# Seven q products of a linear-attention stage, held back to its end

**Trace summary.** One profiled execution on the slowest core, in us unless ns is written; L12 is line 12 of the kernel. 1 busy time (PEld: TensorE's weight loads), 2 busy tenths in 40 slices (PEclk: granted clock), 3 DMA queues, 4 the chain that ended last, 5 costly groups with the idle time before them and its releaser, 6 DMA issues.

```text
span 741.7 us, 15435 instructions; the slowest of 8 cores (736.5 to 741.7 us)
## 1 busy us (share of the span) xinstructions
PE 685.4 (92%) x4145; PEld 542.3 (73%) x4145; DVE 575.7 (78%) x951; ACT 459.5 (62%) x1099; POOL 254.9 (34%) x332
## 2 busy tenths in 40 slices
PE   4599999999968999999789999999977999999993
PEld 3588888889857989989678888888853455555551
DVE  5989999999147777777644599989967789999952
ACT  2367667766616666666656877787755465655651
POOL 4010010100003555555513366757640333333332
PEclk9699999999989999999999999999999999999998
DMA  7993233232515555555113232323310777787877
GB/s 202 237 265 104 89 107 103 91 100 86 155 47 188 167 170 167 172 163 172 44 58 113 88 103 98 106 94 104 101 54 1 84 99 98 104 108 98 108 101 98
DMA packets 60722, 86.16 MB, mean 116 GB/s; under 512 B 5592, under 2 KB 23776, under 8 KB 60640
## 3 DMA queue, kind: packets, MB, share of 16 engines
q1 hardware_dynamic: 46464, 59.72, 26.3%
q0 software_dynamic: 14176, 25.45, 22.4%
HBM read 51.86 MB, written 41.68 MB: 126 GB/s over the span
## 4 chain that ended last, share of the span: by engine, by line
PE 85%; DVE 6%; issue 3%; DMA 2%; ACT 2%; POOL 1%; DVEq 0%; POOLq 0%; SPq 0%; ACTq 0%
PE bank L835 8%; PE bank L676 5%; PE bank L734 4%; PE bank L711 4%; PE bank L698 4%; PE bank L705 4%; PE bank L678 4%; PE bank L921 4%; PE bank L812 4%; PE bank L892 4%; PE bank L868 4%; PE bank L893 4%; PE bank L843 4%; PE bank L936 3%; PE bank L822 3%; PE bank L937 3%
## 5 line engine op out<-in xcount | busy, mean ns | idle before, releaser
L1517 DVE SCALAR_TENSOR_TENSOR ring<-plane_a,taps,ring 128x1024 f32<-128x1024 f32 x112 | 151.6, 1358 | 5.4 <-DVE ring L1517 0.5
L1283 DVE SCALAR_TENSOR_TENSOR ring<-plane_a,taps,ring 128x1024 f32<-128x1024 f32 x105 | 132.8, 1277 | 6.6 <-PE bank L678 4.3
L1636 POOL TENSOR_TENSOR ring_r<-ring,ring_r 128x512 fp32r<-128x512 f32 x31 | 39.9, 1287 | 114.8 <-ACT ring_r L1028 114.8
L1680 POOL DMA_DIRECT2D out<-ring x31 | 26.5, 855 | 123.2 <-DVE ring L1586 100.5
L1615 POOL DMA_DIRECT2D ring_r<-in_patches x32 | 16.9, 534 | 149.8 <-PE bank L678 149.8
L835 PE MATMUL bank<-ring,squares 128*128 128x260 f32 x256 | 61.4, 383 | 1.7 <-DVE ring L1498 1.7
L835 PEld LDWEIGHTS bank<-ring,squares 128*128 128x128 f32 x256 | 48.1, 190 | 19.9 <-issue 14.3
L1498 DVE TENSOR_TENSOR ring<-ring,bank 128x260 f32<-128x260 f32 x128 | 45.8, 420 | 18.1 <-ACT ring L1108 15.9
L676 PE MATMUL bank<-ring,plane_a 128*128 128x128 f32 x256 | 58.2, 310 | 0.0
L976 ACT ACTIVATE ring<-bank 128x128 f32<-128x128 f32 x128 | 33.7, 278 | 31.2 <-PE bank L678 31.2
L678 PE MATMUL bank<-squares,ring 128*128 128x128 f32 x256 | 51.5, 284 | 0.0
(11 more groups left out here) (190 smaller groups left out, 1876.0 us busy)
## 6 DMA issues: line engine op xcount, KB each, us to landing
out<-ring POOLq DMA_DIRECT2D x63, 256.0 KB, 4.4
ring_r<-in_patches POOLq DMA_DIRECT2D x32, 256.0 KB, 3.0
q_scratch<-ring SPq DMA_DIRECT2D x32, 256.0 KB, 2.0
ring<-q_scratch SPq DMA_DIRECT2D x32, 256.0 KB, 2.9
ring<-in_x SPq DMA_DIRECT2D x32, 256.0 KB, 3.6
x_scratch<-ring SPq DMA_DIRECT2D x32, 256.0 KB, 2.4
ring<-x_scratch SPq DMA_DIRECT2D x32, 256.0 KB, 2.6
out<-x_scratch SPq DMA_DIRECT2D x32, 256.0 KB, 3.1
```

What stands on the lines that cost most here:

```text
L1283: v.scalar_tensor_tensor(out=eight(parts(n)), in0=tap_rows(n, own[m]), scalar=taps0[:, own[m]:own[m] + 1], in1=eight(parts(n) if m else se ...
L1517: v.scalar_tensor_tensor(out=eight(convs_v(n)), in0=tap_rows(edge_pair(n), own[m]), scalar=taps1[:, own[m]:own[m] + 1], in1=eight(convs_v( ...
L1636: g.tensor_tensor(rounded(x1_low(t)), flat(x1_out(t)), rounded(x1_high(t)).bitcast(F32), ALU.subtract).then_inc(x1_low_done, 1)
```

**Timings so far.**

| | before |
|---|---|
| time, median of 3 runs | 744.77 us (744.47 to 745.01) |
| the profiled execution, its time | 743.28 us |
| its span (slowest core; all cores 736.5 to 741.7) | 741.7 us |
| TensorE busy | 685.4 us (92%) |
| VectorE busy | 575.7 us (78%) |
| ScalarE busy | 459.5 us (62%) |
| GpSimd busy | 254.9 us (34%) |
| TensorE's share of the chain that ended last | 85% |

**Computes.**

```python
e = conv_general_dilated(x + pf, conv_w, ...) + conv_b
xf = layernorm(e) * ln_g + ln_b
q, k, v = heads(xf @ qkv_w.T);  q = relu(q);  k = relu(k)
d_inv = 1.0 / clip((q * k_sum).sum(-1), 1e-06)
context = einsum('bhnd,bhne->bhde', k, v)      # over all pixels
out = einsum('bhnd,bhde->bhne', q, context) * d_inv
x1 = out @ proj_w.T + proj_b + x
```

**Modification.** The q products of chunks 25 to 31 are taken out of their places. Those of chunks 25 and 26 are made in the last loop steps of the first stage, 27 to 29 one each before and between the small products of the context, and 30 and 31 behind the first two read_outs of the second stage. Their operands (the scaled xf) and their results stay in buffers of their own until then, and two PSUM banks take turns; the x loads of the first four second-stage chunks wait for those buffers. ScalarE's evictions move along: those of 26 to 30 to the end of the first stage, that of 31 behind the second stage's first copy. The loads of the first four q chunks are issued four chunks sooner.

```diff
@@ -268,18 +268,20 @@
             return ring[:, slot, 0:4 * width].rearrange("p (b n) -> p b n", n=width)
+        held_q = STEPS - 7
         def patch(t): return 0 + t % 4
         junk = 5
         patch_w, center_tap = 6, 7
         spread = mix
         def seeds(n): return (32, 34)[n % 2]
-        def xf(t): return 18 + t % 2
+        def xf(t): return (4, 8, 9, 15, 31)[t - held_q] if held_q <= t < STEPS - 2 else 18 + t % 2
         def k_t(t): return 20 + t % 2
         def part(t): return 22 + t % 4
         def parts(n): return part(2 * n)
-        def q_out(t): return (16, 17, 30)[t % 3]
+        def q_out(t): return (22, 23, 34, 35)[t - STEPS + 5] if STEPS - 5 <= t < STEPS - 1 else (16, 17, 30)[(t - int(t == STEPS - 1)) % 3]
         def q_in(t): return 26 + t % 4
         def x_in_b(t): return (4, 8, 9, 15)[t % 4]
         def gram_parts(t): return 0 + 2 * (t % 2)
@@ -362,6 +364,10 @@
             return (26,) if t == STEPS - 3 else (27, 28) if t == STEPS - 2 else (29,)
         def s_bank(t): return (0, 5, 7)[t % 3]
+        def q_bank(t):
+            return 7 if t > held_q and (t - held_q) % 2 else 5
         def small_out():
@@ -587,6 +593,13 @@
                 done(sp, read_made, t, 4)
                 moved(sp, q_stored, chunk_of(t))
                 sp.dma_start(flat(q_in(t)), q_d[chunk_of(t)]).then_inc(q_loaded[t % 4], 16)
+                if t >= 4:
+                    load_x(t)
+            def load_x(t):
+                if t < 4:
+                    done(sp, q_made, held_q + t)
                 done(sp, x1_done, t, 4)
                 sp.dma_start(flat(x_in_b(t)), image_rows(x, chunk_of(t))).then_inc(x_reloaded[t % 4], 16)
@@ -594,9 +607,11 @@
                 done(sp, q_done, t)
                 sp.dma_start(q_d[t], flat(q_out(t))).then_inc(q_stored[t % 4], 16)
-                if t == STEPS - 4:
+                if t == held_q - 1:
                     for n in range(4):
                         load_chunk(n)
+                if held_q <= t < held_q + 4:
+                    load_x(t - held_q)
             def store_x1(t):
@@ -701,8 +716,8 @@
             def make_q(t):
-                done(pe, q_done, t, 1)
-                mm(bank[:, 5, :], weight("q0"), flat(xf(t)), start=True, stop=True).then_inc(q_made, 1)
+                done(pe, q_done, t, 2 if t > held_q else 1)
+                mm(bank[:, q_bank(t), :], weight("q0"), flat(xf(t)), start=True, stop=True).then_inc(q_made, 1)
             def add_context(t):
@@ -712,19 +727,32 @@
                               start=t == 0 and k == 0, stop=t == STEPS - 1 and k == 3)
                 last.then_inc(ctx_added, 1)
+            def first_held_q(t):
+                if t == STEPS - 3:
+                    make_q(held_q)
+            def second_held_q(t):
+                if t == STEPS - 2:
+                    make_q(held_q + 1)
             skewed([(2, last_two_at_once(turn_normed)), (0, center), (0, turn_weights), (0, prepare), (3, add_context), (2, last_two_at_once(make_k)),
-                    (2, before(STEPS - 2, make_q))])
-            make_q(STEPS - 2)
-            make_q(STEPS - 1)
+                    (2, before(held_q, make_q)), (2, first_held_q), (2, second_held_q)])
+            make_q(held_q + 2)
             pe.wait_ge(small_dve, 1)
             nc.tensor.transpose(bank[:, 6, 0:128], ctx_x[:, :], square("ident")).then_inc(small_pe, 1)
+            make_q(held_q + 3)
             pe.wait_ge(small_dve, 2)
             mm(bank[:, 6, 0:128], ctx_t[:, :], weight("v0"), start=True, stop=True).then_inc(small_pe, 1)
-            all_done(pe, q_done)
+            make_q(held_q + 4)
             pe.wait_ge(small_dve, 3)
+            def last_q(t):
+                if t < 2:
+                    make_q(held_q + 5 + t)
             def read_out(t):
@@ -766,6 +794,8 @@
                 x1_low_made(pe, t)
                 done(pe, gelu_done, t, 1)
+                if t == 0:
+                    all_done(pe, q_done)
                 mm_split(bank[:, 5, :], (high("ff1"), low("ff1")), (rounded(x1_high(t)), rounded(x1_low(t)))
                          ).then_inc(ff1_made, 1)
@@ -798,7 +828,7 @@
                 if t >= STEPS - 2:
                     add_gram(t)
-            skewed([(0, read_out), (1, turn_out), (2, project), (3, turn_x1), (4, make_ff1), (5, add_gram_early), (5, make_s),
+            skewed([(0, read_out), (0, last_q), (1, turn_out), (2, project), (3, turn_x1), (4, make_ff1), (5, add_gram_early), (5, make_s),
                     (5, add_gram_late)])
             def columns(t):
@@ -985,7 +1015,7 @@
                     act.wait_ge(small_in, 16 * n_small)
                 done(act, normed, t)
                 done(act, k_made, t, 2)
-                done(act, q_made, t, 2)
+                done(act, q_made, min(t, held_q + 1) if t < STEPS - 2 else held_q - STEPS + 1 + t, 2)
                 op(flat(xf(t)), bank[:, turned_bank(t), :], ACT.Identity, bias=vector("ln_b"), scale=vector("ln_g")).then_inc(scaled, 1)
             def finish_k(t):
@@ -997,8 +1027,16 @@
             def finish_q(t):
                 done(act, q_made, t)
-                moved(act, q_stored, t, 3)
-                op(flat(q_out(t)), bank[:, 5, :], ACT.Relu).then_inc(q_done, 1)
+                if t < STEPS - 5:
+                    moved(act, q_stored, t, 3)
+                if t == STEPS - 1:
+                    moved(act, q_stored, t, 7)
+                op(flat(q_out(t)), bank[:, q_bank(t), :], ACT.Relu).then_inc(q_done, 1)
+            def first_held_q(t):
+                if t == STEPS - 2:
+                    finish_q(held_q)
             def keep_weights(t):
@@ -1010,9 +1048,9 @@
                    ).then_inc(weights_set, 1)
             skewed([(9, last_two_at_once(scale_shift)), (7, square_up), (7, keep_weights), (2, make_seed), (9, finish_k),
-                    (9, before(STEPS - 2, finish_q))])
-            finish_q(STEPS - 2)
-            finish_q(STEPS - 1)
+                    (9, before(held_q, finish_q)), (9, first_held_q)])
+            for t in range(held_q + 1, STEPS - 1):
+                finish_q(t)
             def copy_out(t):
@@ -1020,6 +1058,11 @@
                 done(act, turned, t)
                 done(act, projected, t, 2)
                 op(rounded(out_high(t)), bank[:, 2, :], ACT.Copy).then_inc(out_done, 1)
+            def last_q(t):
+                if t == 0:
+                    finish_q(STEPS - 1)
             def round_x1(t):
@@ -1048,6 +1091,8 @@
                 done(act, ff1_made, t)
                 done(act, s_made, t, 2)
+                if t < 2:
+                    all_moved(act, q_stored)
                 op(flat(gelu(t)), bank[:, 5, :], ACT.Gelu).then_inc(gelu_done, 1)
             def gelu_last(t):
@@ -1070,7 +1115,7 @@
                 if t != STEPS - 3:
                     keep_s(t)
-            skewed([(1, copy_out), (4, gelu_last), (5, keep_s_ahead), (3, copy_x1_t), (5, before_last(keep_s_on)), (4, gelu_on),
+            skewed([(1, copy_out), (1, last_q), (4, gelu_last), (5, keep_s_ahead), (3, copy_x1_t), (5, before_last(keep_s_on)), (4, gelu_on),
                     (2, round_x1)])
             def exponents(t):
@@ -1633,6 +1678,8 @@
                 done(pool, x1_high_done, t)
                 done(pool, ff1_made, t, 4)
+                if t == 2:
+                    all_moved(pool, q_stored)
                 g.tensor_tensor(rounded(x1_low(t)), flat(x1_out(t)), rounded(x1_high(t)).bitcast(F32), ALU.subtract
                                 ).then_inc(x1_low_done, 1)
```

**Effect.** Change in run time: -0.7%.

| | before | after |
|---|---|---|
| time, median of 7 runs | 744.77 us | 739.68 us |
| ratio, 95% interval | | 0.993 (0.9912 to 0.9949) |
| the profiled execution, its time | 743.28 us | 738.84 us |
| its span | 741.7 us | 737.3 us |
| TensorE busy | 685.4 us (92%) | 684.4 us (93%) |

The kernel is 5.1 us faster; TensorE makes the same products, its gaps are smaller.

The account below looks back on a forecast made before the run. TensorE was taken to bound the kernel where the change acts. 3.5 us up to the first read_out plus 2.5 us behind it made 6.0 us, less a little for an imperfect clock: 739.0 us, range 737.4 to 742.0.

Parts of the forecast that it names:

- TensorE bounds the end of the first stage: First stage up to the last context product at 203.73: TensorE runs without gaps and sets the time.
- the context ends 1.9 us sooner: End of first stage: three q products fewer before the last context product, 2.6 us, less about 0.7 us given back.
- 0.7 given back: Last centring product: could begin at 185.2, but VectorE's last convolution tap ends at 185.84, costing about 0.7 us.
- From the end of the context to the first read_out 3.4 us instead of 5.07: Between stages: one q product precedes the transpose, the next delays the second small product about 0.3 us; gain 1.6 us.
- a forecast of 3.5: Start of the first read_out: 3.5 us earlier, from context 1.9 us sooner and a further gain of 1.6.
- The held products keep the clock at 2.4 GHz: Small products and first two divisions: held products fill TensorE's gaps, so the clock stays at 2.4 GHz, not granted 0.50.
- the three read_outs ahead of the first x1 chunk gain some 2.5 us: Start of second stage: two read_outs of 2.17 become about 1.1, transpose and third gain too; some 2.7 us, less a delay.
- The following stages inherit the shift: After the first x1 chunk: stages are TensorE-bound and keep the 6.0 us, less a little for an imperfect clock.
- The other side: Second stage: clock falls anyway, two q products take 1.7 us each, later chunks arrive late, 747 us; slower had chance 0.03.
- the forecast of 6.0 us: Total shift passed to the following stages: 3.5 us at the first read_out plus 2.5 from the read_outs behind it.
- an allowance of 0.2: Behind the first x1 chunk: the forecast took a little off the 6.0 us for an imperfect clock.

**Why the prediction was right, and where it was off.**

The main cause: the change puts q products, which nothing waits for at once, into waits in which TensorE stood idle between the small products of the context and behind the first read_outs. That pays twice. The products no longer take time of their own ahead of the first read_out, and TensorE's clock no longer falls before the first x1 chunk (the first result of the second stage). With five useless products in these holes of the old kernel, and nothing moved, the clock stayed at full up to there and the kernel went from 744.9 to 742.7 us. With the holes of the changed kernel left open and the five last q products in one row ahead of the small products, nothing remained: 746.8 us, although the first stage ended as early as in the changed kernel.

At the first x1 chunk, counted from a mark ahead of the change (GpSimd's load of the patches of chunk 28) and averaged over the cores, the gain is 5.8 us: 1.4 from a context that is ready sooner, 2.3 from the clock (measured with the useless products alone), and the other 2.1 from overlap. The last of these is a difference; with nothing behind the read_outs and two more q products ahead of the small products instead, 1.9 us were lost at the first x1 chunk at an unchanged clock, which shows most of it.

Point by point:

- *TensorE bounds the end of the first stage, and the context ends 1.9 us sooner (2.6 of q products less, 0.7 given back).* The bound was right, the size off: 1.4 us. The 0.7 let the last centring product that needs new convolution taps start at the moment VectorE ends them. VectorE ends them 27.66 us after the mark in both kernels, but TensorE starts 0.46 us after that (187.22 and 187.68 us on the core shown after). So 1.1 us is given back: TensorE waits 0.83 us at chunk 28 and the other 0.22 at chunk 30. The lag of 0.46 us, put at nothing, accounts for the miss.
- *From the end of the context to the first read_out 3.4 us instead of 5.07.* 3.16 measured. The second small product adds 0.23 us to the chain, right behind a q product; before, behind a wait, it added 0.47, and the forecast kept that:

```profile
207.24 0.47 PE bank L723 x2
```

  With the context's smaller gain the first read_out starts 3.4 us sooner, counted from the mark (208.80 - 206.78 + 1.38), against a forecast of 3.5: two errors of opposite sign.
- *The held products keep the clock at 2.4 GHz, and the three read_outs ahead of the first x1 chunk gain some 2.5 us.* Right as far as that chunk: the granted clock is 1.00 instead of 0.50 on all eight cores, read_outs take 1.18 instead of 2.17 us, and the clock alone brought 2.3 us at the first x1 chunk. On the core that the prediction read, the third read_out wasn't slow (1.17 us before, too); on six of the other seven it took 2.15. The products behind the read_outs aren't needed for the clock: without them it stayed at 1.00 too.
- *The following stages inherit the shift.* Not whole, and this is the step that failed most. Of the 5.8 us at the first x1 chunk 4.6 are left at the eighth division. 1.0 of the loss arises up to the fifth division, at the load of q chunk 4, which is issued behind the store of the first x1 chunk: from the first x1 chunk to the fifth division it was 5.6 us before (mean of the cores) and 6.7 after. The fifth read_out, which waits for this load, starts 4.8 us after the first x1 chunk instead of 4.4. And it takes 1.72 us on average instead of 1.17, since on five of the eight cores (0, 1, 3, 4 and 6) the clock falls after all, behind the wait for the load; before, no core's fifth read_out was slow. First the chain's row of such a core (6), then its busy time by stretch (PE, PEld, DVE, ACT, POOL; then granted clock, DMA share, GB/s):

```profile
215.88 4.13 DMA ring<-q_scratch
```
```profile
215.00:220.00 5.00, 2.06 (x16) 1.64 (x14) 3.48 (x7) 2.94 (x5) 2.05 (x2) 0.97 0.63 144
220.00:223.00 3.00, 2.85 (x13) 2.88 (x14) 0.49 (x2) 0.00 (x0) 0.49 (x1) 0.50 0.91 234
```

  Cores 2, 5 and 7 of the same execution pass there without the drop and reach the eighth division 76.4 us after the mark, the five others at 78.2; before, the mean was 82.1. So on the cores that kept the clock nearly the whole shift was inherited. Why the load takes longer (4.13 us on core 6; 3.15 on the core shown before) wasn't tried.
- *The other side: the clock falls all the same and the kernel ends at 747 us.* It didn't come about. 746.8 us is what the kernel took with the same seven products held back and the holes left open, but by another way: no q product stood in its second stage. Where the products stand decides, not that they are held back.

739.0 us were forecast and 739.7 measured. Up to the first x1 chunk the forecast of 6.0 us came out at 5.8, with a context gain too large by 0.5 us and a way to the first read_out too long by 0.2. Behind it 1.2 us were lost on the mean core, against an allowance of 0.2. That the kernel's time, which is that of the slowest core, still gained 5.1 us, more than the 4.4 that the mean core of the profiled executions kept to the end, is luck as far as the forecast goes.

**What to carry to other kernels.**

Where two engines work by turns on small things, look for bulk products that nobody waits for yet and put them into the gaps one by one, with a result buffer each. Ask for each gap what the clock does behind it: useless products in the old kernel are a cheap way to measure that share alone. Follow the clock past the stretch that was mended, on every core: here it fell again at a later wait. When products are taken out of a stage, the engine that was just behind sets the new limit; count from the end of its last operation, and add the lag until the other engine starts.

**What the runs showed of the hardware.**

The clock fell without any long wait. In the kernel before, TensorE's waits between the last context product and the first read_out were 0.89, 0.54 and 1.10 us on the core shown, with products between them, and the first read_out ran at half the clock:

```profile
205.49 1.10 PE L705 MATMUL bank<-ring,weights 128*128 128x512 f32 x2 [0.89 <-ACT ring L1001]
206.42 0.27 PE L721 MATMUL bank<-squares,ctx_x 128*128 128x128 f32 x1
207.24 0.46 PE L723 MATMUL bank<-weights,ctx_t 128*128 128x128 f32 x2 [0.54 <-DVE ctx_t L1346]
208.80 2.15 PE L734 MATMUL bank<-read,ring 128*128 128x136 f32 x8 [1.10 <-DVE read L1353]
```

The moment differs between cores of one execution: behind the same waits core 7 made its first read_out in 1.17 us, and only the second took 2.15.

Single waits of 1.81 and 1.37 us between whole read_outs, with nothing to fill them, left the clock at 1.00 in the run with nothing behind the read_outs, which kept the small products' holes filled. And ahead of the fifth read_out of the changed kernel a wait of 2.80 us left it at 1.00 on core 7, while it fell behind 2.68 us on core 0, whose row comes first:

```profile
218.70 2.15 PE L762 MATMUL bank<-read,ring 128*128 128x136 f32 x8 [2.68 <-DMA ring<-q_scratch]
```
```profile
219.88 1.17 PE L762 MATMUL bank<-read,ring 128*128 128x136 f32 x8 [2.80 <-DMA ring<-q_scratch]
```

So the length of one wait doesn't tell it.

The Trainium skill, in "TensorE: Matmul & The Clock Gate", section "A second HAM failure mode: psum-queue depth-cycling", says of another kernel that TensorE "micro-idles between MM groups frequently enough that HAM oscillates" between its two clocks; HAM is the block that gates the engine's clock, MM a matmul. The rows of the kernel before agree that short waits between groups can be enough, 0.50 behind waits of at most 1.10 us; here they come from VectorE's and ScalarE's answers.
